# A recommender's forward pass on one core: the order of the work at its end, and the place of three loads

## The chip, the cores and the metric

The kernel runs on 1 core of one Trainium2 chip. The metric is the device time of one execution in microseconds (us). The core's engines are called by their short names: PE is TensorE's matmul, PEld its weight load, DVE is VectorE, ACT is ScalarE, POOL is GpSimd, SP is SyncE, which here only issues DMAs. POOL issues the indirect DMAs.

## The reference

For 2048 samples it sums three things: the first and second order terms of a factorization machine over 26 fields, and a network of two layers over the fields' embeddings, a title's embedding and a video's. Cut to what matters:

```python
emb = second_tables[f_idx, idx] * Xv[:, :, None]              # 2048 x 26 x 32, a gathered row each
fm_first_order = first_tables[f_idx, idx] * Xv
sum_emb = jnp.sum(emb, axis=1)
fm_second_order = 0.5 * (sum_emb * sum_emb - jnp.sum(emb * emb, axis=1))
title_emb = jnp.sum(title_table[title_feature] * title_value[:, :, None], axis=1)   # 20 words each
video_emb = video_feature @ video_W.T + video_b
deep_emb = jnp.concatenate([emb.reshape(B, F * E), title_emb, video_emb], axis=1)   # 2048 x 896
x = jax.nn.relu(deep_emb @ W1 + b1)                            # 512 wide
x = jax.nn.relu(x @ W2 + b2)                                   # 256 wide
total = fm_first_order.sum(1) + fm_second_order.sum(1) + x.sum(1) + bias[0]
```

## The kernel before

The samples are taken in 16 tiles of 128, one sample to a partition. Of each tile, most fields' rows are gathered from the table in HBM by POOL, one indirect DMA for one field (line 447). The last four fields are found on chip instead: PE multiplies one-hot matrices with the tables held in SBUF (`candidates`, lines 835 and 836; each table is there as a high part and a rest, both made from pieces that SP loads, `load_piece`), and DVE picks the right row out of the candidates (`look_up`, lines 616 and 621). From tile 2 on all four are; in the last tile only three are, and the fourth of these fields is gathered. In five tiles, the last among them, one more field's rows come by single DMAs of SP, and ACT copies them into place (`take_rows`, line 1045).

The title's embedding is a matmul too. `products` (line 798) makes the matrix of word weights, ACT copies it out of PSUM (line 999), `title` multiplies it with the title table in 49 blocks (`HI`), which the trace shows as 98 matmuls of line 810, into four groups of 32 partitions of `ptitle`. ACT copies the four groups (`title_groups`, line 1007), PE adds them up with one small matmul (`fold_title`, line 818), ACT copies the result into `xt` (line 1012). In the trace every matmul of 32-bit data of these lines counts twice.

PE turns each tile's scaled rows (`transpose`, line 888), ACT copies them to `xt`, PE does the first layer (line 898), ACT the ReLU with bias (line 1081), and PE the second layer of that tile one tile later (`second_layer`, line 866), whose sum lies in `pt[0]`. DVE adds its bias (`second_bias`, line 630), ACT sums the ReLU (line 1023).

The last tile (number 15) is cut into shares, so that its first layer can begin ahead of its last gathered rows: share 0 holds the fields 0 to 15, share 1 the fields 24 and 25, share 2 the fields 16 to 19, share 3 the fields 20 to 23. Of each, DVE scales the rows (line 674), PE turns them (`share_transposes`, line 847), ACT copies them to `xt` (`copy_share`, line 1052), and PE adds their blocks to the first layer (`share_first_layer`, line 854). Line 931 puts the second bias into PSUM, line 937 is the second layer of the last tile. The turned shares 0 and 1 lie in banks 3 and 2 of `pw`, share 2's in `pt[1]`, where the title's sums are too, and share 3's in `pt[0]`.

What sets the order: each engine runs a list written out by hand, with semaphores between the lists. PE's list for the end, which the change touches, is in words: first half of the title's blocks; turn share 0; second half of the title; turn share 1; second layer of tile 14; first layer of share 0's first two blocks; `fold_title`; first layer of its other two blocks; turn share 2; first layer of shares 1 and 2, with the bias and the turning of share 3 between or behind; first layer of share 3; second layer. ACT's list there: copy share 0, copy share 1, copy the video's part, `title_groups`, `title`, `take_rows`, `second_sum`, then copy shares 2 and 3. DVE's: two look-ups, scale share 0, the third look-up, scale share 1, `second_bias` of tile 14, scale share 2, scale share 3, the sums. The second layer of a tile waits until the look-up of the third own field has read `pt[0]`, as both use it.

At the start, SP's list issues the tables' pieces, W1, W2, the biases and the first words. From the ninth on each piece waits until DVE has split the one that was in its place (`rest_ready`). `weights_loaded` counts the W1 parts, W2, and the biases together, eight DMAs.

Of the kernel before, what the change touches and what calls it, by code (L numbers as in the profile page):

```python
# [15 lines left out]
H1, H2 = 512, 256  # L16
P = 128
# [10 lines left out]
OWN = 4  # L28
# [55 lines left out]


WORDS = 2 * GROUPS
TITLE_STAGES = [range(0, HI // 2), range(HI // 2, HI)]
FIRST_STAGES = [range(n * HI // 4, (n + 1) * HI // 4) for n in range(4)]


# [35 lines left out]
def build(nc, table, own_table, own_index, title_table, field_index, field_value, title_index, title_value, video_t, video_wt,  # L126
# [8 lines left out]
    with ctx:  # L135
# [141 lines left out]
        word_constants_loaded = sem("word_constants_loaded")  # L277
        values_loaded = sem("values_loaded")
        weights_loaded = sem("weights_loaded")
        title_loaded = sem("title_loaded")  # L280
        video_loaded = sem("video_loaded")
        index_step = sem("index_step")
# [63 lines left out]
        def _(sp):  # L346
# [41 lines left out]
            sp.dma_start(w1_sb[0:FREST, KB - 1, :], w1[(KB - 1) * P:F * E, :]).then_inc(weights_loaded, 16)  # L388
            sp.dma_start(w1_sb[TITLE, KB - 1, :], w1[F * E:(F + 1) * E, :]).then_inc(weights_loaded, 16)
            sp.dma_start(w1_sb[VIDEO, KB - 1, :], w1[(F + 1) * E:(F + 2) * E, :]).then_inc(weights_loaded, 16)  # L390
            sp.dma_start(w2_sb[:], w2.rearrange("(k p) n -> p k n", p=P)).then_inc(weights_loaded, 16)
            sp.dma_start(b1_sb[:], b1).then_inc(weights_loaded, 16)
            sp.dma_start(b2_sb[:], b2.to_broadcast([P, H2])).then_inc(weights_loaded, 16)
            sp.dma_start(bias_sb[:], bias.to_broadcast([P, 1])).then_inc(weights_loaded, 16)

            def reload_words(p):

# [9 lines left out]
            sp.wait_ge(q_written, 16)  # L407
            load_q(2, 0)
            reload_words(1)
            for n in range(EARLY, len(PIECES)):  # L410
                load_piece(n)

            def load_rows(first, last):
# [25 lines left out]
            sp.dma_start(out, total[:]).then_inc(out_written, 16)  # L439
            sp.wait_ge(out_written, 16)  # L440

        WEIGHTS = 8 * 16

        @block.gpsimd
        def _(pool):
# [16 lines left out]
        def _(dve):  # L462
# [161 lines left out]
            def second_bias(t, sums, summed, count):  # L624

                if t == 0:
                    dve.wait_ge(weights_loaded, WEIGHTS)
                dve.wait_ge(summed, count)
                dve.wait_ge(deep_ready, t + 1)
                nc.vector.tensor_tensor(h2[:], b2_sb[:], sums, ALU.add).then_inc(h2_biased, 1)  # L630
# [26 lines left out]
            def last_fields():  # L657

                t, s = TILES - 1, 1
                dve.wait_ge(squared, t + 1)  # L660
                dve.wait_ge(value_moved, TILES)
                for n, (a, b) in enumerate(SHARES):
                    f, g = a * FPB, min(b * FPB, F)
                    if n == 1:

                        look_up(t, s, OWN - 2)
                        dve.wait_ge(looked_up, looked_up_ahead(t) + OWN)
                    if n == 2:
                        second_bias(t - 1, ph2, h2_summed, t)

                    dve.wait_ge(share_gathered[n], 16 * len(share_fields(a, b)))
                    if f <= SP_FIELD < g:
                        dve.wait_ge(rows_taken, len(SP_TILES))
                    nc.vector.tensor_tensor(scaled[s][:, f * E:g * E].rearrange("p (f e) -> p f e", e=E),  # L674
                                            rows[s][:, f:g, 0:E],
                                            fvalue_p[:, f:g].unsqueeze(2).to_broadcast([P, g - f, E]),
                                            ALU.mult).then_inc(share_scaled, 1)
                nc.vector.tensor_tensor(weighted[:], rows[s][:, :, E], fvalue_p,
                                        ALU.mult).then_inc(scaled_ready, 1)
                dve.wait_ge(scaled_ready, TILES)  # L680
                nc.vector.tensor_reduce(fieldsum[s][:], scaled[s][:].rearrange("p (f e) -> p e f", e=E),
                                        AXX, ALU.add).then_inc(sums_ready, 1)
                nc.vector.tensor_reduce(first[:, t:TILES], weighted[:], AXX, ALU.add).then_inc(total_step, 1)
# [81 lines left out]
            own_one_hots(TILES - 1, 1, 2)  # L765
            look_up(TILES - 1, 1, 0)
            one_hots(PAIRS - 1, 1, [3])
            look_up(TILES - 1, 1, 1)
            last_fields()

            dve.wait_ge(squared, TILES + 2)
            dve.wait_ge(weights_loaded, WEIGHTS)
            nc.vector.tensor_tensor(sum_of_sq[:, TILES - 1:TILES], sum_of_sq[:, TILES - 1:TILES], early_squares[:],
                                    ALU.add).then_inc(total_step, 1)
            dve.wait_ge(total_step, 2)
# [11 lines left out]
        def _(pe):  # L787
# [59 lines left out]
                    last = nc.tensor.transpose(share_pt[n][0:w, k - a, :], scaled[1][:, P * k:P * k + w], ident[:])  # L847
                last.then_inc(share_transposed, 1)

            def share_first_layer(blocks, end=False):  # L850

                for m in range(KH):
                    for k in blocks:
                        last = nc.tensor.matmul(last_ph1[m], w1_sb[:, k, m * P:(m + 1) * P], xt[1][:, k, :],  # L854
                                                start=(k == 0), stop=end)
                    if end:
                        last.then_inc(last_h1_summed, 1)

            def second_layer(t, s):

                pe.wait_ge(h1_ready, t + 1)
                if 2 in own_of(t + 1):

                    pe.wait_ge(picked_ready, looked_up_ahead(t + 1) + 4)
                for k in range(KH):
                    last = nc.tensor.matmul(ph2, h1[s][:, k, :], w2_sb[:, k, :], start=(k == 0), stop=(k == KH - 1))  # L866
                last.then_inc(h2_summed, 1)

            def tile(u, s):
                t = 2 * u + s  # L870

                before_last = isinstance(t, int) and t == TILES - 2
                own = own_of(t + 1)[0:OWN - 1] if before_last else own_of(t + 1)
                ahead = isinstance(t, int) and t == 0
                if ahead:
                    pe.wait_ge(weights_loaded, WEIGHTS)
                else:
                    products(t + 1, 0)
                    second_layer(t - 1, 1 - s)
                    fold_title(t)  # L880
                    candidates(t + 1, 0)

                pe.wait_ge(scaled_ready, t + 1)
                pe.wait_ge(title_ready, t + 1)
                pe.wait_ge(h2_biased, t + 1)
                for k in range(KB):
                    n = min(P, F * E - P * k)
                    last = nc.tensor.transpose(pt[k // FPB][0:n, k % FPB, :], scaled[s][:, P * k:P * k + n], ident[:])  # L888
                    if k in (FPB - 1, KB - 1):
                        last.then_inc(transposed, 1)  # L890
                if not ahead:
                    products(t + 1, 1)

                for m in range(KH):
                    for k in range(KB):
                        if m == 0 and k in (0, FPB):
                            pe.wait_ge(xt_ready, 2 * t + (1 if k == 0 else 2))
                        last = nc.tensor.matmul(ph1[:, m, :], w1_sb[:, k, m * P:(m + 1) * P], xt[s][:, k, :],  # L898
                                                start=(k == 0), stop=(k == KB - 1))
                last.then_inc(h1_summed, 1)  # L900
                products(t + 1, 2)
                if not ahead:
                    candidates(t + 1, 1)
                products(t + 1, 3)
                for k in (2, 3):
                    if k in own:
                        candidates(t + 1, k)
                title(t + 1, TITLE_STAGES[0])
                if before_last:

                    share_transposes(0)
                title(t + 1, TITLE_STAGES[1])
                if before_last:
                    share_transposes(1)
                    second_layer(t, s)

                    pe.wait_ge(share_xt_ready, 2)

            def last_tile():

                s = 1

                share_first_layer(range(0, FPB // 2))
                fold_title(TILES - 1)
                share_first_layer(range(FPB // 2, FPB))
                pe.wait_ge(title_ready, TILES)
                share_transposes(2)
                for n, (a, b) in enumerate(SHARES[1:], 1):
                    if n == len(SHARES) - 1:

                        nc.tensor.matmul(last_ph2, ident[:], b2_sb[:], start=True, stop=False)  # L931
                        share_transposes(n)
                    pe.wait_ge(share_xt_ready, n + 1)
                    share_first_layer(range(a, b), end=(n == len(SHARES) - 1))
                for k in range(KH):
                    pe.wait_ge(last_h1_ready, k + 1)
                    last = nc.tensor.matmul(last_ph2, h1[s][:, k, :], w2_sb[:, k, :], start=False,  # L937
# [50 lines left out]
        def _(act):  # L988
# [66 lines left out]
            def tile(t):  # L1055
# [36 lines left out]
                high_parts(10, 2 * JS)  # L1092

                if t == TILES - 2:
                    copy_share(0)
                    copy_share(1)
                    nc.scalar.activation(xt[1][VIDEO, KB - 1, :], video_emb[VIDEO_OF[1], PAIRS - 1, :], ACT.Copy)
                    title_groups(t + 1)
                    title(t + 1, 1)
                else:  # L1100
                    title_groups(t + 1)

# [132 lines left out]
```

## Time and profile before

| | us |
|---|---|
| median of 3 runs | 463.94 (461.12, 463.94, 463.99) |
| profiled execution, device time | 460.91 |
| its span, first to last instruction | 459.1 |
| POOL busy, 357 instructions | 335.3 (73%) |
| PE busy, 5620 matmuls | 427.1 (93%) |
| PEld busy | 369.8 (81%) |
| DVE busy | 376.3 (82%) |
| ACT busy | 238.1 (52%) |
| granted TensorE clock, mean of the span | 0.978 |

How to read it: busy time is an average over the whole span, and the stages differ. The chain of waits is followed back from the last instruction to what released it. "issue" is time in which an engine waited for nothing that the profile shows. Of the span's chain 71% is POOL's line 447 and 23% issue. The rest lies almost wholly in the last 20 us. A start time plus a duration of one row can run a little past the start of the next, since matmuls are pipelined and their ends modelled. The granted clock is a share of full speed: 1.00 is 2.4 GHz, 0.50 is 1.2 GHz.

### The profile page before, as it was taken

What the parts mean: (1) busy time and instruction counts of PE and PEld (TensorE: products, weight loads), DVE (VectorE), ACT (ScalarE), POOL (GpSimd) and SP (SyncE); (2) the same over time, 40 slices, a digit from 0 to 9 for tenths busy, and PEclk for the clock granted to TensorE, in tenths of its full rate; (3) what the DMA queues carried; (4) which work ended last, traced back from release to release, by engine and by line L of the source; (5) the groups of instructions that cost most, each with busy time, mean ns of one, the idle gap of its engine ahead of it and who ended that gap; (6) DMA issues with size and microseconds to landing.
All of it is one profiled execution on the core that took longest, in us unless ns stands there. A gap on an engine that the chain in (4) does not pass through costs nothing.

```text
span 459.1 us, 15457 instructions
## 1 busy us (share of the span) xinstructions
PE 427.1 (93%) x5620; PEld 369.8 (81%) x5620; DVE 376.3 (82%) x639; ACT 238.1 (52%) x546; POOL 335.3 (73%) x357
## 2 busy tenths in 40 slices
PE   0589599999999999999999999999999999999977
PEld 0257489889898888989898898888889888888966
DVE  6989899887889978878988787998879798877722
ACT  1766745447183544718354471736438163652813
POOL 5777777777777777777777777777777777777770
PEclk9769979999999999999999999999999999999999
DMA  6966431211111111011112011120111111111100
GB/s 208 344 197 185 131 97 16 39 16 16 26 17 38 15 26 15 14 37 14 27 16 37 14 14 25 16 37 14 25 14 16 26 14 26 14 14 16 15 15 3
DMA packets 25451, 21.23 MB, mean 46 GB/s; under 512 B 9954, under 2 KB 24252, under 8 KB 25276
## 3 DMA queue, kind: packets, MB, share of 16 engines
q1 hardware_dynamic: 13740, 14.56, 10.5%
q0 software_dynamic: 11296, 5.99, 9.9%
q8 instruction: 16, 0.26, 0.2%
q14 instruction: 31, 0.25, 0.2%
q10 hardware_dynamic: 368, 0.16, 0.1%
HBM read 20.65 MB, written 0.02 MB: 45 GB/s over the span
## 4 chain that ended last, share of the span: by engine, by line
POOL 71%; issue 23%; PE 3%; DMA 1%; DVE 0%; POOLq 0%; ACT 0%; ACTq 0%; DVEq 0%
POOL rows L447 71%; PE pw L854 1%; DMA rows<-in_table,fslot 1%; DMA fbase<-in_field_base 0%; PE pf L937 0%; PE pt L866 0%; PE pt L810 0%; POOLq L135 0%; PE pw L847 0%; DVE scaled L674 0%; PE pf L931 0%; ACT h L1124 0%; PE pt L818 0%; ACT xt L1052 0%; PE pt L847 0%
## 5 line engine op out<-in xcount | busy, mean ns | idle before, releaser
L447 POOL DMA_INDIRECT rows<-in_table,fslot x353 | 335.1, 949 | 111.9 <-issue 108.4
L835 PE MATMUL pf<-own_high,q_hot 128*128 128x462 f32 x301 | 114.8, 381 | 0.0
L836 PE MATMUL pf<-own_rest,q_hot 128*128 128x462 f32 x301 | 112.2, 373 | 0.0
L999 ACT ACTIVATE weight<-pw 128x784 f32<-128x784 f32 x128 | 103.2, 870 | 5.3 <-PE pw L798 3.3
L898 PE MATMUL pt<-xt,w_sb 128*128 128x128 f32 x840 | 97.8, 277 | 0.4 <-ACT xt L1067 0.4
L898 PEld LDWEIGHTS pt<-xt,w_sb 128*128 128x128 f32 x840 | 94.9, 192 | 1.2 <-ACT xt L1067 0.6
L557 DVE TENSOR_TENSOR lo_hot<-lo,beside 128x2048 bf16<-128x2048 bf16 x64 | 77.8, 1216 | 0.0
L606 DVE TENSOR_TENSOR q_hot<-q_row,beside 128x896 fp32r<-128x896 f16 x43 | 46.5, 1082 | 23.3 <-PE pf L836 23.3
L835 PEld LDWEIGHTS pf<-own_high,q_hot 128*128 128x128 f32 x301 | 56.7, 188 | 9.1 <-issue 2.8
L836 PEld LDWEIGHTS pf<-own_rest,q_hot 128*128 128x128 f32 x301 | 56.7, 188 | 6.0
L621 DVE TENSOR_REDUCE rows<-picked 128x33 f32<-128x462 f32 x58 | 59.1, 1019 | 2.0
L1007 ACT ACTIVATE title_sums<-pt 128x128 f32<-128x128 f32 x16 | 4.4, 277 | 101.9 <-PE pt L810 101.9
L798 PEld LDWEIGHTS pw<-hi_part,lo_hot 60*128 60x128 bf16 x2048 | 31.2, 94 | 27.9 <-issue 11.9
L810 PE MATMUL pt<-weight,ttable 128*32 128x128 f32 x1568 | 50.5, 278 | 0.8 <-ACT weight L999 0.8
L810 PEld LDWEIGHTS pt<-weight,ttable 128*32 128x32 f32 x1568 | 44.8, 112 | 7.7 <-issue 7.6
L798 PE MATMUL pw<-hi_part,lo_hot 60*128 60x49 bf16 x2048 | 38.4, 184 | 12.8 <-DVE hi_part L560 9.4
L835 PE MATMUL pt<-own_high,q_hot 128*128 128x462 f32 x105 | 41.6, 396 | 0.0
L836 PE MATMUL pt<-own_rest,q_hot 128*128 128x462 f32 x105 | 40.2, 383 | 0.0
L555 DVE TENSOR_TENSOR hi_part<-key,beside 128x800 bf16<-128x800 bf16 x64 | 36.2, 566 | 0.5
L560 DVE TENSOR_TENSOR hi_part<-hi_part,beside 128x800 bf16<-128x800 bf16 x64 | 36.2, 566 | 0.0
L1067 ACT ACTIVATE xt<-pt 128x512 f32<-128x512 f32 x15 | 9.0, 597 | 50.3 <-PE pt L888 50.3
L1033 ACT ACTIVATE q_hot<-q_row,q_minus 128x128 fp32r<-128x128 f16 x105 | 32.3, 388 | 0.4
(133 smaller groups left out, 431.5 us busy)
## 6 DMA issues: line engine op xcount, KB each, us to landing
sp_rows<-in_table SPq DMA_DIRECT2D x640, 0.1 KB
rows<-in_table,fslot POOLq DMA_INDIRECT x353, 2.3
piece<-in_own_table SPq DMA_DIRECT2D x10, 231.0 KB
q_row<-q_rows SPq DMA_DIRECT2D x14, 128.0 KB
xt<-in_own_table SPq DMA_DIRECT2D x7, 231.0 KB
w_sb<-in_w SPq DMA_DIRECT2D x1, 1536.0 KB
h<-in_own_table SPq DMA_DIRECT2D x6, 231.0 KB, 3.8
weight<-in_video_t SPq DMA_DIRECT2D x1, 1024.0 KB, 4.8
```

The costliest lines, as they stand in the source:

```text
L447: pool.indirect_dma_start(out=rows[s][:, f, :], out_offset=None, in_=table, in_offset=bass.IndirectOffsetOnAxis(ap=fslot[s][:, f:f + 1], a ...
L555: nc.vector.tensor_tensor(by_two(hi_part[c % RING]), pairs(key2, c, W), against(W), ALU.is_equal).then_inc(hi_hot_ready, 1)
L557: nc.vector.tensor_tensor(by_two(lo_hot[c % RING]), pairs(lo2, c, P), against(P), ALU.is_equal)
L560: nc.vector.tensor_tensor(by_two(hi_part[c % RING]), by_two(hi_part[c % RING]), pairs(part_p, c, W), ALU.mult).then_inc(hots_ready, 1)
L606: nc.vector.tensor_tensor(q_hot[k % 2][:], q_row[s][:, k, :].unsqueeze(1).to_broadcast([P, JS, P]), q_of_p.unsqueeze(2).to_broadcast([P, J ...
L621: nc.vector.tensor_reduce(rows[s][:, G + k, :], picked[:].rearrange("p c e -> p e c"), AXX, ALU.add).then_inc(looked_up, 1)
L798: last = nc.tensor.matmul(pw[:, 2 * half + i, n * HI:(n + 1) * HI], lo_hot[c % RING][words_of, g, :], hi_part[c % RING][words_of, g, 0:HI] ...
L810: last = nc.tensor.matmul(ptitle[g * E:(g + 1) * E, :], ttable[:, h, :], weight[:, h, :], start=(h < FPB), stop=(h >= HI - FPB))
L835: nc.tensor.matmul(cand_p[k], hot[:, j, :], own_high[k][:, j, :], start=(j == 0), stop=False)
L836: last = nc.tensor.matmul(cand_p[k], hot[:, j, :], own_rest[k][:, j, :], start=False, stop=(j == JS - 1))
L898: last = nc.tensor.matmul(ph1[:, m, :], w1_sb[:, k, m * P:(m + 1) * P], xt[s][:, k, :], start=(k == 0), stop=(k == KB - 1))
L999: nc.scalar.activation(weight[:, :, first_item:first_item + n * GI].rearrange("p h (n i) -> p i h n", i=GI), pw[:, 2 * half:2 * half + 2, ...
```

## The change

PE's list for the end becomes: all 49 blocks of the title at once; second layer of tile 14; `fold_title`; turn share 0 and share 1; first layer of share 0, all four blocks; turn share 2; first layer of share 1; the second bias; turn share 3; first layer of share 2; first layer of share 3; second layer. ACT does the video's part, `title_groups` and `title` first, and copies shares 0 and 1 behind them. DVE does the third look-up ahead of scaling share 0. SP issues W2, the second bias and the last bias behind the first five of the later pieces, with a semaphore of their own, on which only the second layer, the second bias and the last sums wait.

```diff
-TITLE_STAGES = [range(0, HI // 2), range(HI // 2, HI)]
...
-            sp.dma_start(w2_sb[:], w2.rearrange("(k p) n -> p k n", p=P)).then_inc(weights_loaded, 16)
             sp.dma_start(b1_sb[:], b1).then_inc(weights_loaded, 16)
-            sp.dma_start(b2_sb[:], b2.to_broadcast([P, H2])).then_inc(weights_loaded, 16)
-            sp.dma_start(bias_sb[:], bias.to_broadcast([P, 1])).then_inc(weights_loaded, 16)
...
-            for n in range(EARLY, len(PIECES)):
+            for n in range(EARLY, EARLY + LATE_SLOTS):
+                load_piece(n)
+            sp.dma_start(w2_sb[:], w2.rearrange("(k p) n -> p k n", p=P)).then_inc(second_loaded, 16)
+            sp.dma_start(b2_sb[:], b2.to_broadcast([P, H2])).then_inc(second_loaded, 16)
+            sp.dma_start(bias_sb[:], bias.to_broadcast([P, 1])).then_inc(second_loaded, 16)
+            for n in range(EARLY + LATE_SLOTS, len(PIECES)):
                 load_piece(n)
...
-        WEIGHTS = 8 * 16
+        WEIGHTS, SECOND = 5 * 16, 3 * 16
...
                     if n == 1:
-
-                        look_up(t, s, OWN - 2)
                         dve.wait_ge(looked_up, looked_up_ahead(t) + OWN)
...
-            look_up(TILES - 1, 1, 1)
+            for k in range(1, OWN - 1):
+                look_up(TILES - 1, 1, k)
             last_fields()
...
-            def share_first_layer(blocks, end=False):
+            def share_first_layer(n):
 
                 for m in range(KH):
-                    for k in blocks:
+                    if n == 0:
+
+                        pe.wait_ge(share_xt_ready, 1 if m < 2 else 2)
+                    elif m == 0:
+                        pe.wait_ge(share_xt_ready, n + 1)
+                    for k in range(*SHARES[n]):
...
             def second_layer(t, s):
 
+                if isinstance(t, int) and t == 0:
+                    pe.wait_ge(second_loaded, SECOND)
...
-                title(t + 1, TITLE_STAGES[0])
-                if before_last:
-
-                    share_transposes(0)
-                title(t + 1, TITLE_STAGES[1])
-                if before_last:
-                    share_transposes(1)
-                    second_layer(t, s)
-
-                    pe.wait_ge(share_xt_ready, 2)
+                title(t + 1, range(HI))
 
             def last_tile():
 
                 s = 1
 
-                share_first_layer(range(0, FPB // 2))
+                second_layer(TILES - 2, 1 - s)
                 fold_title(TILES - 1)
-                share_first_layer(range(FPB // 2, FPB))
+
+                share_transposes(0)
+                share_transposes(1)
+                share_first_layer(0)
                 pe.wait_ge(title_ready, TILES)
                 share_transposes(2)
-                for n, (a, b) in enumerate(SHARES[1:], 1):
-                    if n == len(SHARES) - 1:
-
-                        nc.tensor.matmul(last_ph2, ident[:], b2_sb[:], start=True, stop=False)
-                        share_transposes(n)
-                    pe.wait_ge(share_xt_ready, n + 1)
-                    share_first_layer(range(a, b), end=(n == len(SHARES) - 1))
+                share_first_layer(1)
+
+                nc.tensor.matmul(last_ph2, ident[:], b2_sb[:], start=True, stop=False)
+                share_transposes(3)
+                share_first_layer(2)
+                share_first_layer(3)
...
                 if t == TILES - 2:
-                    copy_share(0)
-                    copy_share(1)
                     nc.scalar.activation(xt[1][VIDEO, KB - 1, :], video_emb[VIDEO_OF[1], PAIRS - 1, :], ACT.Copy)
                     title_groups(t + 1)
                     title(t + 1, 1)
+                    copy_share(0)
+                    copy_share(1)
```

## Rows read from the trace of the kernel before

**Rows 1.** The page, groups of instructions: count | busy us, mean ns | idle before, releaser

```profile
L447 POOL DMA_INDIRECT rows<-in_table,fslot x353 | 335.1, 949 | 111.9 <-issue 108.4
...
L836 PE MATMUL pf<-own_rest,q_hot 128*128 128x462 f32 x301 | 112.2, 373 | 0.0
```

**Rows 2.** The chain that ended last, last 20 us: start us, us, what

```profile
439.05 2.38 DMA rows<-in_table,fslot
...
442.30 0.66 PE pw L847 x4
442.95 1.65 PE pt L810 x50
...
444.83 1.73 PE pt L866 x8
446.56 1.79 PE pw L854 x16
448.35 0.34 PE pt L818 x2
...
450.66 0.11 PE pt L847
450.77 1.79 PE pw L854 x16
452.56 0.43 PE pf L931 x2
...
453.47 1.16 PE pw L854 x8
454.63 1.80 PE pf L937 x8
```

**Rows 3.** Windows: A:B us, busy of PE, PEld, DVE, ACT, POOL, granted clock, DMA share, GB/s

```profile
437.00:442.30 5.30, 2.32 (x53) 1.69 (x52) 0.74 (x2) 0.00 (x0) 4.08 (x5) 1.00 0.10 15
442.30:453.50 11.20, 10.83 (x118) 9.58 (x118) 4.62 (x9) 3.62 (x12) 3.97 (x5) 1.00 0.06 10
```

**Rows 4.** Timeline of PE: a title uncut and what follows it; the last title's first half

```profile
413.85 3.03 PE L810 MATMUL pt<-weight,ttable 128*32 128x128 f32 x98
416.80 0.58 PE L798 MATMUL pw<-hi_part,lo_hot 60*128 60x49 bf16 x32
...
437.80 1.52 PE L810 MATMUL pt<-weight,ttable 128*32 128x128 f32 x48
```

**Rows 5.** Timeline of ACT, POOL and DVE at the end: copy, last gather, scaling of shares

```profile
442.99 0.60 ACT L1052 ACTIVATE xt<-pw 128x512 f32<-128x512 f32 x1 [6.71 <-PE pw L847]
...
446.54 0.94 POOL L447 DMA_INDIRECT rows<-in_table,fslot  x1 [0.30 <-issue]
...
447.62 0.29 DVE L674 TENSOR_TENSOR scaled<-rows,beside 128x128 f32<-128x128 f32 x1 [0.60 <-DMA rows<-in_table,fslot]
...
449.35 0.29 DVE L674 TENSOR_TENSOR scaled<-rows,beside 128x128 f32<-128x128 f32 x1 [1.44 <-ACT rows L1045]
```

**Rows 6.** Timeline of PE: second layer of tiles 0, 1 and 13, fold, transposes

```profile
67.15 2.00 PE L866 MATMUL pt<-w_sb,h 128*128 128x256 f32 x8
...
93.98 1.99 PE L866 MATMUL pt<-w_sb,h 128*128 128x256 f32 x8
...
417.32 2.00 PE L866 MATMUL pt<-w_sb,h 128*128 128x256 f32 x8
...
419.24 0.41 PE L818 MATMUL pt<-title_sums,fold_sb 128*32 128x128 f32 x2
...
422.62 0.72 PEld L888 LDWEIGHTS pt<-ident,scaled 128*128 128x128 f32 x7 [0.23 <-DVE weighted L645]
```

**Rows 7.** Timeline of SP's queue: W2 issued; the pieces behind the first five

```profile
31.85 0.43 SPq L391 DMA_DIRECT2D w_sb<-in_w  x1
...
44.26 0.94 SPq L372 DMA_DIRECT2D piece<-in_own_table  x2
```

**Rows 8.** Timeline of PE in a stretch at a granted clock of 0.50

```profile
60.30 0.59 PE L836 MATMUL pt<-own_rest,q_hot 128*128 128x462 f32 x1
```

More of the change, by code:

```diff
@@ L279, in build @@
         weights_loaded = sem("weights_loaded")
+        second_loaded = sem("second_loaded")
         title_loaded = sem("title_loaded")
@@ L626, in second_bias @@
                 if t == 0:
-                    dve.wait_ge(weights_loaded, WEIGHTS)
+                    dve.wait_ge(second_loaded, SECOND)
                 dve.wait_ge(summed, count)
@@ L767, in _ @@
             one_hots(PAIRS - 1, 1, [3])
-            look_up(TILES - 1, 1, 1)
+            for k in range(1, OWN - 1):
+                look_up(TILES - 1, 1, k)
             last_fields()
             dve.wait_ge(squared, TILES + 2)
-            dve.wait_ge(weights_loaded, WEIGHTS)
+            dve.wait_ge(second_loaded, SECOND)
             nc.vector.tensor_tensor(sum_of_sq[:, TILES - 1:TILES], sum_of_sq[:, TILES - 1:TILES], early_squares[:],
@@ L848, in share_transposes @@
                 last.then_inc(share_transposed, 1)
-            def share_first_layer(blocks, end=False):
+            def share_first_layer(n):
                 for m in range(KH):
-                    for k in blocks:
+                    if n == 0:
[3 more added lines that the diff above has]
+                    for k in range(*SHARES[n]):
                         last = nc.tensor.matmul(last_ph1[m], w1_sb[:, k, m * P:(m + 1) * P], xt[1][:, k, :],
-                                                start=(k == 0), stop=end)
-                    if end:
+                                                start=(k == 0), stop=(n == len(SHARES) - 1))
+                    if n == len(SHARES) - 1:
                         last.then_inc(last_h1_summed, 1)
             def second_layer(t, s):
+                if isinstance(t, int) and t == 0:
+                    pe.wait_ge(second_loaded, SECOND)
                 pe.wait_ge(h1_ready, t + 1)
```

## The prediction

> **What bounds the kernel now.** I read the page's groups first. POOL issues 353 gathers of 949 ns, and all but 3.5 of its 111.9 us of idle time is "issue", about 0.3 us between two of them [rows 1]: POOL runs from the first gather to the last without waiting, so up to the last gathers the time is POOL's. The chain of waits says the same and then changes hands: the last gather of share 0 is issued at 439.05 and its landing starts the scaling 2.38 us later. From 442.30 on the chain is PE's, instruction behind instruction, to the last second layer, with one short wait for a copy of ACT ahead of 453.47 [rows 2]. The windows show the same from the engines' side: between 437.00 and 442.30 PE is busy for 2.32 us of 5.30, between 442.30 and 453.50 for 10.83 of 11.20 [rows 3]. So PE first stands still for share 0's rows, and then has a queue of work that nothing but PE holds up. What is late at the end is PE, and much of what it does there (half the title, the second layer of tile 14) needed no row of the last tile and could have been done in the idle time.
>
> How far PE lags over the whole run: the second layer comes every 26.83 us where nothing stops PE (67.15 to 93.98). Thirteen such periods are 348.8 us, and it took 350.2 (67.15 to 417.32), so PE waited 1.4 us in all that time. At 422.62 its transposes waited 0.23 us for scaled rows: here PE is level with the gathers [rows 6].
>
> **The change, part by part.**
>
> 1. Title uncut. The first half starts at 437.80 in both kernels. An uncut title takes 2.95 us until the next matmul starts (413.85 to 416.80), so it ends at 440.75. That takes the second half, 1.65 us, out of the busy stretch [rows 2, 4].
>
> 2. Second layer of tile 14 and the fold directly behind. The second layer took 1.73 us in the chain, the fold 0.34 [rows 2]. In another tile with this very order the fold starts 1.92 us behind the second layer [rows 6], since it is the wait for ACT's copy of the four groups; I take 1.92. The second layer writes `pt[0]`, which the third look-up must have read. DVE has that look-up moved ahead of share 0: the candidates end ahead of the title at 437.80, and DVE is idle for 4.56 us of the window there [rows 3], so it is done well ahead of 440.75 and costs nothing. Without this cover, if the look-up had stayed behind share 0's scaling, PE would wait until about 443. The fold ends at 440.75 + 1.92 + 0.34 = 443.01, above share 0's scaling (over by 442.30), so that PE no longer waits for it.
>
> 3. Shares 0 and 1 turned late. 0.66 us for share 0 from 443.01, 0.23 for share 1 (the 1.88 us from 442.95 to 444.83 less the title's 1.65) [rows 2], to 443.90. Share 1's gather is the one issued 1.25 us behind 439.05, so its rows are there near 442.7 and DVE, which no longer has a look-up in between, has scaled them by about 443. Now a new wait: the first layer of share 0 needs ACT's copy. That began 0.69 us behind the start of the turning and took 0.60 [rows 2, 5]: 443.01 + 0.69 + 0.60 = 444.30, with about 0.05 to react 444.35. Before, 3.6 us of other PE work hid this copy; now PE stands for 0.45 us. Share 1's copy follows on ACT during the first 16 matmuls and is hidden by them.
>
> 4. The rest of PE's list is the same work in another order. First layer of share 0: 1.79 + 1.97 = 3.76 us (the second of these is 450.66 less 448.35 less the fold's 0.34); turning share 2: 0.11; share 1's blocks: half of 1.79, 0.90; bias 0.43; turning share 3: 0.11; share 2's blocks 0.89 [rows 2]. From 444.35 that makes 448.11 for the turning of share 2, 449.55 for share 3's, and 450.55 for the first layer of share 3.
>
> 5. Do the rows come in time? Share 2 was scaled from 447.62 for 0.29 and waited for its DMA, so 447.91 at the earliest: 0.2 us ahead of 448.11. Share 3's last gather is issued at 446.54; with the 2.38 us of share 0's last it lands at about 448.9 [rows 2]. Before, the scaling waited until 449.35 for ACT's copy of the SP field, which stood in ACT's list behind the fold; now the fold is at 443 and that copy is done near 445. Scaling then ends near 449.3, 0.25 us ahead of 449.55 [rows 5]. Share 3 gets turned one stage ahead of its use, so ACT's copy (0.3) hides beside share 2's blocks (0.89), where before PE stood for it. Both margins are small: later landings by 0.5 us would cost up to that. So PE stays the bound, by a hair.
>
> 6. Behind it nothing changes: 1.16 and 1.80 us of matmuls, ReLU, last sum, store. DVE's sums need share 3, which comes no later than before, and the squares on ACT stay under the second layer.
>
> The sum: share 3's first layer starts at 450.55 instead of 453.47, 2.9 us earlier [rows 2]. Bounds: nothing at all if PE comes to 437.80 late by as much as it idled before; 3.1 us if the fold takes 1.73 rather than 1.92.
>
> 7. W2 and two biases behind five pieces. The three issues, some 1.4 us, leave SP's list near 31.85 and go to where SP waited for pieces to be split, ahead of 44.26 [rows 7]. The five pieces are issued about 1.4 us earlier. Who gains? ACT's copies of the first two stood behind its own work, not behind their DMA, and POOL's row shows no wait that a load could shorten. W2 is first read by the second layer at 67.15 [rows 6], more than 20 us behind its new issue. Cost 0; bounds: 0.3 us either way, one gap between gathers more or less, for 0.5 MB then moves beside later gathers. I take 0.
>
> Profiled execution: 460.91 − 2.9 = 458.0, span 459.1 − 2.9 = 456.2. The profiled execution lies 3.0 us under the median of the three runs; I carry the same difference over: 463.94 − 2.9 = 461.0, 0.6% faster. A change under 1% (4.6 us) is about what a measurement of this kernel cannot tell from none.
>
> **Rivals.**
>
> A. *The level of the runs.* Two of three runs are near 464, one and the profiled one near 461. That spread is as large as my gain. With the gain and a median on the lower level: 461.1 − 2.9 = 458.2, over 1% faster on paper. For it: of four executions two were low. Against it: nothing in the change picks the level. Chance 0.17.
>
> B. *PE comes late to the end.* Before, an idle stretch of 3.0 us (439.3 to 442.3) swallowed a late PE; the new list has 0.45 us. Early on PE ran at a granted clock of 0.50, where a 462 column matmul took 0.59 us against 0.373 [rows 1, 8]. In runs where such stretches last some 8 us longer, PE loses about 0.37 × 8 = 3 us, gets 1.4 back while it waits for gathers, and arrives 1.6 us late: before feels nothing, after loses 1.6 of its 2.9. That gives 462.6; at 3.0 us late the gain is gone, 463.9. If the runs near 464 are such runs this is the likeliest case; but the same swallowing speaks against an early delay as their cause. Chance 0.25.
>
> C. *Slower: the clock falls in the tail.* The new list has several short waits in a row: 0.45 us for the copy, and near ones at shares 2 and 3. If the granted clock fell to 0.50 at the first, the some 9 us of PE work left would take up to 0.59/0.373 − 1 = 0.58 times longer, 5.3 us more: 461.0 + 5.3 = 466.3, slower than before by 0.5%; if it fell already in the title (15 us of work left) it is 8.7 us, 469.7, 1.2% slower. It decides from 2.9/0.58 = 5 us of PE work at the low clock on. Against it: the clock was 1.00 through the idle 3.0 us of before and behind them [rows 3]. The Trainium skill, TensorE: Matmul & The Clock Gate, "A second HAM failure mode: psum-queue depth-cycling", says that many small idle times between groups of matmuls can make the clock swing to the low level; the trace shows no such swing behind one longer idle time, and by that rule the end would be this rival's. Chance 0.04, half of it over 1%.
>
> D. *POOL slower.* The end rides on 353 gathers one behind the other, so anything that slows them counts in full. W2 now flies beside other gathers. To lose the gain takes 2.9 us on the gathers of one stretch, three times their idle of 0.3 for some ten of them; no row shows that. Chance 0.04, 464.
>
> **Numbers.** Forecast 461.0, chance 0.50: with the margins of step 5 its own range is 460.4 to 461.8. With A below (to 457.6, for 3.1 us and a little spread) and B above (to 464.3) the range is 457.6 to 464.3. Faster by over 1%: 0.17 (A). Slower by over 1%: 0.03. Within 1%: 0.80.
>
> **What the profile after would show.** Step 1: 98 matmuls of line 810 in one row at 437.8, PE without an idle of 3 us near 440. Step 2: the second layer at 440.8, the look-up at 438. Step 3: ACT's copy of share 0 from 443.7, and a PE wait of near 0.45 us for it. Step 5: share 3's scaling no longer released by ACT, and before 449.5. The sum: the first layer of share 3 near 450.6. Step 7: W2 issued near 37, everything from 60 to 437 as before. Wrong if PE waits for DVE at a share for over 0.5 us, if the second layer waits for the look-up, or if the last gather is not at 446.5.

## The result, and the profile after

The changed kernel takes 459.01 us (median of 8 runs, 458.04 to 459.90), the kernel before 462.92 us (8 runs, 461.12 to 464.75). The ratio is 0.991, with a 95% interval from 0.989 to 0.993: 3.9 us less, where I had forecast 2.9 less. The direction and the range held. But the gain is a third larger than its sum, and the interval (3.1 to 5.0 us) leaves my 2.9 out. The two profiled executions hide this: 459.83 after against 460.91 before, only 1.1 us.

The chain of waits of the changed kernel, its last 18 us (start us, us, what):

```profile
440.83 3.37 DMA rows<-in_table,fslot
...
444.32 0.70 DVE scaled L674
445.02 0.04 issue
445.07 0.67 PE pw L848 x4
445.74 0.02 issue
445.76 0.61 ACT xt L1053
446.37 0.04 issue
446.41 3.84 PE pw L860 x32
450.25 0.11 PE pt L848
450.36 0.89 PE pw L860 x8
451.25 0.43 PE pf L932 x2
451.68 0.11 PE pt L848
451.79 1.79 PE pw L860 x16
453.58 1.80 PE pf L938 x8
```

And the timelines of PE and POOL ahead of and beside it (start us, us, engine, line):

```profile
439.67 3.03 PE L811 MATMUL pt<-weight,ttable 128*32 128x128 f32 x98
442.63 1.99 PE L874 MATMUL pt<-w_sb,h 128*128 128x256 f32 x8
444.55 0.41 PE L819 MATMUL pt<-title_sums,fold_sb 128*32 128x128 f32 x2
...
448.32 0.94 POOL L449 DMA_INDIRECT rows<-in_table,fslot  x1 [0.30 <-issue]
```

What answers to [rows 2, 4]: the title is one row of 98 matmuls, second layer and fold stand ahead of the turning of share 0, and the last 16 matmuls of the first layer (shares 2 and 3) run without the wait that stood ahead of 453.47.

These two executions can't be compared by their ends, because POOL issued its last gather at 446.54 before [rows 5] and at 448.32 after. All 14 profiles of this study have that last issue somewhere between 446.1 and 448.3. Nearly all of that spread arises in the first 75 us: from the 55th gather's issue to the last it is 372.3 to 372.6 us in all twelve profiles that have all the gathers. It does not go with the edits. So I read every profile from the last gather's issue to the end of the span. Before that was 12.56 us (459.1 − 446.54), after it is 9.68 (458.0 − 448.32). By this measure the profiled pair shows a gain of 2.9 us, as in my sum. So the missing part of the gain may come from executions of the kernel before that look otherwise than the one I had read.

### The profile page after: what moved, and what is told of

Same layout as the page of the kernel before. It is cut to its first block, busy times and chain, and to the rows that moved or that the text cites. A ratio compares the mean times of both kernels' runs of the same rounds, so it can differ in the third digit from the quotient of the medians.

```text
span 458.0 us, 15457 instructions
## 1 busy us (share of the span) xinstructions
PE 427.1 (93%) x5620; PEld 368.8 (81%) x5620; DVE 376.4 (82%) x639; ACT 237.7 (52%) x546; POOL 336.0 (73%) x357
## 4 chain that ended last, share of the span: by engine, by line
POOL 72%; issue 24%; PE 2%; DMA 1%; DVE 0%; POOLq 0%; ACT 0%; ACTq 0%; DVEq 0%
POOL rows L449 72%; PE pw L860 1%; DMA rows<-in_table,fslot 1%; DMA fbase<-in_field_base 0%; PE pf L938 0%; POOLq L134 0%; DVE scaled L674 0%; PE pw L848 0%; ACT xt L1053 0%; PE pf L932 0%; ACT h L1125 0%; PE pt L848 0%; DVE fslot L474 0%; DVE fslot L470 0%; DVE scaled L472 0%
## 5 line engine op out<-in xcount | busy, mean ns | idle before, releaser
L645 DVE TENSOR_TENSOR scaled<-rows,beside 128x832 f32<-128x832 f32 x15 | 15.3, 1021 | 23.2 <-DMA rows<-in_table,fslot 23.2
```

## The experiments

Where no other base is named, an edit is one against the kernel before. "The end" is the time from the last gather's issue to the end of the span.

**Which half of the change.** The new order with the old loads, and the old order with the new loads. The edit of the first, against the changed kernel:

```diff
+            sp.dma_start(w2_sb[:], w2.rearrange("(k p) n -> p k n", p=P)).then_inc(second_loaded, 16)
             sp.dma_start(b1_sb[:], b1).then_inc(weights_loaded, 16)
+            sp.dma_start(b2_sb[:], b2.to_broadcast([P, H2])).then_inc(second_loaded, 16)
+            sp.dma_start(bias_sb[:], bias.to_broadcast([P, 1])).then_inc(second_loaded, 16)
...
-            sp.dma_start(w2_sb[:], w2.rearrange("(k p) n -> p k n", p=P)).then_inc(second_loaded, 16)
-            sp.dma_start(b2_sb[:], b2.to_broadcast([P, H2])).then_inc(second_loaded, 16)
-            sp.dma_start(bias_sb[:], bias.to_broadcast([P, 1])).then_inc(second_loaded, 16)
```

> The new order of the end with W2 and the two biases loaded where the kernel before loads them. Theory END (all of the gain lies in the end, and my sum was short because share 0's rows land later in most executions than in the one I read, which costs the kernel before in full and the new one only beyond its 0.7 us of PE work in hand): 3.7 to 4.1 us faster than before, as fast as the whole change. Rival LOADS (the 1 us above my 2.9 comes from the start, through POOL's gaps beside fewer loads): 2.9 us faster, 1 us slower than the whole change.

Measured: 458.52 us against 463.56 of before, ratio 0.990 (0.988 to 0.992). That is 5.0 us by the medians, 3.6 to 5.7 by the interval. One of its six runs took 461.25 us, at a mean clock of 0.992, and no profile shows why.

The second has the three loads and their semaphore of the change, and nothing else of it.

> The end as before, only W2 and the two biases are loaded behind five pieces. END: no difference from before, within 0.3 us. LOADS: 1 us faster than before.

Measured: 463.23 us, ratio 1.000 (0.998 to 1.001). And the changed kernel beside them on the same chip:

> The changed kernel once more, beside the others on the same chip. Both theories: 3.9 us faster than before (3.1 to 5.0).

Measured: 458.84 us, ratio 0.989 (0.987 to 0.991), 4.7 us by the medians. So all of the gain lies in the end and the moved loads are worth nothing that can be measured: the theory LOADS falls. END has the place right and the reason wrong. It supposed that share 0's rows land later in most executions of the kernel before, and in all six profiles with the old order DVE began 2.4 to 2.6 us behind their last issue, as in the one I had read. The kernel with the old end and moved loads gave the real clue. Its end took 14.24 us (460.9 − 446.66), not 12.56. Its PE timeline, and the windows (A:B us; busy of PE, PEld, DVE, ACT, POOL; granted clock, DMA share, GB/s):

```profile
442.46 0.92 PE L850 MATMUL pw<-ident,scaled 128*128 128x128 f32 x4 [2.98 <-DVE scaled L677]
443.31 3.08 PE L813 MATMUL pt<-weight,ttable 128*32 128x128 f32 x50
```

```profile
439.50:442.50 3.00, 0.04 (x1) 0.04 (x1) 0.78 (x2) 0.00 (x0) 2.39 (x3) 1.00 0.15 17
442.50:443.00 0.50, 0.50 (x4) 0.48 (x4) 0.50 (x1) 0.00 (x0) 0.20 (x2) 0.72 0.07 16
443.00:446.10 3.10, 3.10 (x52) 2.48 (x50) 1.23 (x3) 0.60 (x1) 2.49 (x3) 0.50 0.18 22
446.10:450.00 3.90, 3.90 (x28) 3.42 (x25) 0.62 (x2) 0.85 (x3) 1.20 (x2) 1.00 0.07 9
```

PE stood idle for 2.98 us, just as long as in the profile I had predicted from, and behind it the granted clock fell to 0.50, that is 1.2 GHz. The window of the idle time itself still shows 1.00: in this profile and the two that follow, the stretch at 0.50 begins 0.3 to 1.2 us after PE has started again. In the chain the title's second half took 3.00 us where it had taken 1.65 [rows 2], and the turning of share 0 took 0.92 instead of 0.66: 1.6 us of the 1.7 by which the ends differ. The profile I had predicted from was one in which the clock stayed up.

**How often it falls.** The kernel before, unchanged, was profiled in two more executions.

> The kernel before, one more look at the clock of its tail. CLOCK: if the clock falls in most executions, this one shows 0.50 somewhere between 442 and 446 with a chance of about 0.7, and then some 14.2 us from the last gather's issue to the end instead of 12.6.

> The kernel before, a third look at the clock of its tail. CLOCK: with a chance of about 0.7 a stretch at 0.50 between 442 and 446, and the end some 14.2 us behind the last gather's issue.

Both show it. The first:

```profile
438.56 1.52 PE L810 MATMUL pt<-weight,ttable 128*32 128x128 f32 x48
442.95 0.66 PE L847 MATMUL pw<-ident,scaled 128*128 128x128 f32 x4 [2.87 <-DVE scaled L674]
443.54 3.12 PE L810 MATMUL pt<-weight,ttable 128*32 128x128 f32 x50
```

Ends of 14.02 us (461.3 − 447.28) and 14.15 us (460.8 − 446.65), with times of 463.14 and 462.59 us. So in three of four profiles with the old end the clock falls, and costs 1.5 to 1.7 us. None of the six profiles with the new end and its look-up in place (the changed kernel twice, the old loads, the early bias, the late turning, one gather less) shows a clock other than 1.00 between 437 and 450.

Four profiles are few, but every run has its mean granted clock on record. Where a profile shows the clock up in the tail, the mean of its span is 0.977 to 0.978, or 0.993. Where it shows a fall, the mean is 0.973 to 0.974, or 0.989. The large step between the pairs lies in the first 60 us (0.84 to 0.85 there, or 0.95 to 0.97). The small one, 0.004, is the fall itself: some 3.4 us at 0.50 (442.7 to 446.1 in the windows above) in 460. Sorted by these values, within 0.001, of the 49 runs of the kernel before that ran beside the experiments 33 had fallen and 9 had not; 7 lie between, at 0.982 or 0.985, and can't be sorted. On the chip with the most of both kinds the medians are 463.1 us for 14 fallen runs and 461.7 for 8 others. All 32 runs of the five kernels with the new end and its look-up in place have the higher values. So the clock falls in about four of five executions of the kernel before. This sorting rests on the 14 profiles, which all obey it.

**Filling the idle time.** If the clock is what is missing, the kernel before must get faster by doing more work, in its old order:

```diff
                 title(t + 1, TITLE_STAGES[0])
                 if before_last:
+                    pe.wait_ge(picked_ready, looked_up_ahead(t + 1) + 3)
+                    for _ in range(6):
+                        nc.tensor.matmul(last_ph2, ident[:], b2_sb[:], start=True, stop=True)
```

> The kernel before, with six idle matmuls (ident by b2, 256 columns, 0.43 us each) put behind the title's first half, where PE stood idle for 3 us; nothing reads what they write, and the order is otherwise that of before. Theory CLOCK (in most executions of the kernel before, TensorE's clock falls to 0.50 behind that idle time and costs 1.6 us on the title's second half; the change gains this beside its 2.9): 1 to 1.6 us faster than before though it does more work, and a clock of 1.00 in the tail. Rival ORDER (the gain is the order alone): no faster than before, within 0.3 us.

Measured: 461.92 us against 462.83, ratio 0.998 (0.996 to 0.999). That is 1.1 us faster by the ratio, between 0.4 and 1.9, and 0.9 by the medians. Its PE timeline and window:

```profile
439.63 2.86 PE L912 MATMUL pf<-b_sb,ident 128*128 128x256 f32 x12
442.64 0.65 PE L847 MATMUL pw<-ident,scaled 128*128 128x128 f32 x4
443.23 1.72 PE L810 MATMUL pt<-weight,ttable 128*32 128x128 f32 x50
```

```profile
442.00:446.00 4.00, 3.85 (x63) 2.98 (x62) 2.46 (x4) 1.36 (x4) 3.09 (x4) 1.00 0.17 20
```

The clock stays at 1.00, the title's second half is back at 1.72 us, and the end is 12.59 us. ORDER predicted no difference and is outside the interval. The clock is confirmed: 11 of its 12 runs have the mean clock of an execution without a fall (the other, 0.981, can't be sorted). Its average worth, 1.1 us of 1.6, fits the kernel before beside it, which had fallen in 14 of 22 runs that can be sorted.

**One part alone: the title uncut.** Everything else in the order of before.

```diff
-                title(t + 1, TITLE_STAGES[0])
+                title(t + 1, range(HI))
                 if before_last:
-
                     share_transposes(0)
-                title(t + 1, TITLE_STAGES[1])
-                if before_last:
                     share_transposes(1)
```

> The kernel before with one part of the change: all 49 title blocks ahead of the turning of share 0, the rest in the order of before. CLOCK: 1.65 us for the half title moved into the idle time plus 1 to 1.6 us because only 1.5 us of idle time are left, 2.6 to 3.2 us faster. ORDER: 1.6 us faster.

Measured: 464.95 us against 462.83, ratio 1.005 (1.003 to 1.007). It is slower by 2.1 us, and both expectations missed even the sign. The profile tells why:

```profile
438.83 3.02 PE L810 MATMUL pt<-weight,ttable 128*32 128x128 f32 x98
444.48 0.66 PE L847 MATMUL pw<-ident,scaled 128*128 128x128 f32 x4 [2.62 <-DVE scaled L674]
446.36 0.30 PE L847 MATMUL pw<-ident,scaled 128*64 128x128 f32 x1 [1.23 <-DVE scaled L674]
446.50 3.08 PE L866 MATMUL pt<-w_sb,h 128*128 128x256 f32 x8
449.37 2.51 PE L854 MATMUL pw<-xt,w_sb 128*128 128x128 f32 x16
```

Three things took the gain away. Share 1 is not scaled yet, since DVE does the third look-up ahead of it. The title's second half used to cover that, and now PE waits 1.23 us. Share 0's rows come later: its turning begins 4.50 us behind its last gather's issue at 439.98, before it was 3.25 (439.05 to 442.30, [rows 2]). And the two idle times are followed by a stretch at 0.50: the second layer's 8 matmuls take 2.92 us in the chain instead of 1.73, the next 16 take 2.30 instead of 1.79. From the turning's start to the second layer's it is 2.18 us instead of 2.53. The sum is 1.25 − 0.35 + 1.19 + 0.51 = 2.6 us, and the ends differ by 2.6 (15.13 against 12.56). That is against an execution of before with its clock up; against one with a fallen clock the ends differ by 1.0 (15.13 against 14.1). The 2.1 us of the medians is against a mixture, and four of the seven runs here have a mean clock of 0.971, lower than the profiled one's 0.989, so they lost more than it shows. The title's move alone doesn't pay. Which of its companions would be enough no run shows, except that the look-up is needed, as follows.

**One part undone: the look-up.** Against the changed kernel:

```diff
-            for k in range(1, OWN - 1):
-                look_up(TILES - 1, 1, k)
+            look_up(TILES - 1, 1, 1)
...
                     if n == 1:
+                        look_up(t, s, OWN - 2)
```

> The changed kernel with one part undone: DVE does the third look-up behind the scaling of share 0 again. The second layer of tile 14 then waits for it, until about 0.8 us behind share 0's scaling; second layer, fold, and the copy of the title come after that and share 0's turning behind them: 2.5 to 3 us slower than the changed kernel. Rival (the second layer has slack): no difference.

Measured: 463.04 us, ratio to the kernel before 1.000 (0.999 to 1.003). That is over 4 us slower than the changed kernel (ratios 0.989 and 0.991); one step of the change undone takes back all of it. The profile shows more than the expected 2.5 to 3 us of wait. The second layer starts 6.42 us behind the title (437.60 to 444.02), in the changed kernel 2.96: 3.5 us, since share 0's rows, and with them the scaling ahead of the look-up, were late here too (DVE began at 442.58, 3.79 us behind their last issue at 438.79). The rest is again the clock, which is 0.50 from 444.5 to 447.8. From the second layer's start to the turning of share 0 it is 3.87 us instead of 2.44, another 1.4. In the chain the second layer takes 3.30 us:

```profile
443.19 0.70 DVE picked L618
444.02 3.30 PE pt L874 x8
447.32 0.57 PE pt L819 x2
```

**One part undone: share 3 turned early.** Against the changed kernel:

```diff
-                share_transposes(3)
                 share_first_layer(2)
+                share_transposes(3)
                 share_first_layer(3)
```

> The changed kernel with one part undone: share 3 is turned behind the first layer of share 2, so that PE waits for ACT's copy again. From the chain of before (0.35 us of wait and 0.26 us more for the first layer of share 3 behind a wait) 0.6 us slower than the changed kernel. Rival (share 3's copy is hidden anyway): no difference.

Measured: 459.02 us, ratio to before 0.992 (0.990 to 0.994). By the medians it can't be told from the changed kernel, which was not beside it on that chip. The profile decides: the end is 10.40 us instead of 9.68, and the chain has the wait for the copy back, with 0.89 and 1.16 us for what is one row of 1.79 in the changed kernel:

```profile
450.37 0.89 PE pw L860 x8
...
451.41 0.28 ACT xt L1053
...
451.74 1.16 PE pw L860 x8
```

So this part is worth 0.6 to 0.7 us (the changed kernel's two ends are 9.68 and 9.84), as expected here: 0.35 of wait and 0.26 more for a first layer that starts behind a wait. The prediction had counted the wait and left out the 0.26.

**Who is late at share 0.** One gather less in the last tile, in both kernels:

```diff
-                for f in share_fields(a, b):
+                for f in share_fields(a, b)[n == 0:]:
```

> The kernel before without the last tile's gather of field 0 (its row in the sum is a stale one); all later gathers are issued 1.25 us earlier, PE's work is the same. The end hangs on share 0's landing: 1.25 us faster than before, and up to 1.6 us more where the idle time, 1.7 us now instead of 3.0, no longer lets the clock fall.

> The changed kernel without that same gather (its row is a stale one). If PE comes to share 0 no earlier than its rows do (my step 2): at most 0.3 us faster than the changed kernel, 459.0 to 458.7. Rival (the rows are the bound, by the late landing of share 0): 0.9 to 1.25 us faster.

Measured: the kernel before 460.57 us against 463.37, ratio 0.994 (0.991 to 0.996), 2.8 us faster (1.9 to 4.0) for 1.25 us of gather. Its idle time is down to 1.64 us, the title's second half takes 1.65 in the chain, and all five runs have the mean clock of an execution without a fall: the surplus over 1.25 is the clock. The changed kernel 458.26 us, ratio 0.989 (0.986 to 0.991), about the changed kernel's own 0.989 and 0.991. By the medians of different chips it is 0.6 to 0.75 us faster, more than the expected 0.3 and less than the rival's 0.9, so the profiles have to decide. From the title's start to the end of the span it takes 18.20 us, the changed kernel 18.33 and 18.48. So an earlier share 0 is worth 0.1 to 0.3 us: PE all but sets the end there, as step 2 had it.

**Better than both.** The matmul of the second bias goes where PE waits for ACT's copy of share 0. Against the changed kernel:

```diff
                 share_transposes(1)
+                nc.tensor.matmul(last_ph2, ident[:], b2_sb[:], start=True, stop=False)
                 share_first_layer(0)
...
-                nc.tensor.matmul(last_ph2, ident[:], b2_sb[:], start=True, stop=False)
```

> The changed kernel with the matmul of the second bias (0.43 us of PE in the chain) put between the turning of share 1 and the first layer of share 0, where PE waits about 0.65 us for ACT's copy. END, with PE as the bound behind share 0: 0.4 us faster than the changed kernel, and share 3's turning then has no more than 0.2 us in hand. Rival (the rows of share 2 or 3 are the bound there): no faster than the changed kernel.

Measured: 457.93 us against 458.84 of the changed kernel beside it and 463.56 of before; ratio to before 0.988 (0.986 to 0.990). The intervals of the two overlap, and 0.9 us by the medians is more than the 0.43 there is to gain. The end is 9.33 us instead of 9.68 to 9.84, as the expected 0.4, and the bias is out of the chain:

```profile
444.75 3.84 PE pw L860 x32
448.59 0.11 PE pt L848
448.70 0.89 PE pw L860 x8
449.59 0.11 PE pt L848
449.70 1.79 PE pw L860 x16
```

This version has the lowest median here.

## Why the prediction was right or wrong

**What bounds.** Right. POOL's gathers set the time up to the last tile, PE behind them, and the whole gain lies in PE's list for the end (old loads: the full gain; old end: none).

**Step 1** (title ends 2.95 us after its start): right, 439.67 to 442.63 is 2.96. Alone it is a loss, which the step did not say; it named the cover of the look-up only for the second layer.

**Step 2** (1.92 + 0.34, no wait for share 0): 1.92 and 0.34 as said. But PE did wait for share 0: the fold is over at 444.89 and the turning starts at 445.07, released by DVE's scaling, 0.2 us late. The other profiles of the new end show 0.17 to 0.25, or nothing. The look-up's cover was right, and dear: without it 4 us.

**Step 3**: from the start of share 0's turning to its first layer I had 0.69 + 0.60 + 0.05 = 1.34 us, and it is 1.34 (445.07 to 446.41). PE stands idle for some 0.6 of them rather than 0.45, since the turning of share 1 overlaps with share 0's. One thing was off: share 0's rows were taken to be scaled from 2.5 us behind their last issue. In all seven profiles with the title uncut and no gather left out they came about 1 us later: here DVE began 3.5 us behind that issue (440.83 to 444.32), in the others up to 3.8. I had 0.7 us of PE work in hand there, so it cost only the 0.2 us of step 2.

**Steps 4 to 6**: the work of step 4 took 0.07 us more than said (the first layer of share 0 is 3.84, not 3.76). Step 6 said that nothing changes and had 1.16 us for the first layer of share 3; without a wait ahead of it this takes 0.26 us less. Share 3 was scaled from 450.72, released by its DMA and no longer by ACT, 0.67 us ahead of its turning at 451.68, so with more in hand than the 0.25 I had.

**Step 7** (loads worth 0): right, within the −0.5 to 0.8 us that the interval of that run leaves.

**The sum against the profiled execution** came out at 2.9 us, and that is partly luck. The first layer of share 3 started 13.01 us behind the title's start (439.67 to 452.68), where steps 1 to 5 gave 12.75 (437.80 to 450.55): 0.26 us late, by the rows of share 0 and the longer first layer. The 0.26 that step 6 left out made up for it.

**The step that failed is the carry from that execution to the median**: "The profiled execution lies 3.0 us under the median of the three runs; I carry the same difference over". The difference was no constant of the chip. Some 1.6 us of it were, as far as the later runs show, a cost of the very idle time that the change removes, so it must not be carried over. An execution of the kernel before with a fallen clock has an end of 14.1 us against 9.7, so the change gains some 4.4 us on it, and 2.9 on the others. With 33 falls in 42 that gives 4.1, and 3.9 was measured. (The clocks of the eight runs behind the 462.92 are not on record, so this takes the share of falls from the other runs.) On the chip where 12 of 13 runs had fallen the same sum gives 4.3, and 4.7 was measured (4.2 to 6.1 by the interval). The forecast of 461.0 lies 2.0 us above the 459.01 for two reasons of equal size: the gain was 1.0 us larger, and the level was 1.0 us lower, since the median of my three runs was 463.94 and that of eight is 462.92. The second is chance.

**The rivals.** C had the right mechanism in the wrong kernel. I asked whether the clock would fall in the new tail and took the 1.00 of [rows 3] as evidence against it. That was one execution of a kernel in which it falls in about four of five. What came of C is that the short waits of the new list, of 0.6 us and less, never brought the clock down in 32 runs. The Trainium skill, TensorE: Matmul & The Clock Gate, "HAM oscillation — how this bites in real kernels", says that a wait for data between groups of matmuls, when it is long enough, puts the clock back to the low level, so that the next group starts at it. Three profiles of the old end agree with it (0.50 behind 2.87 to 2.98 us idle), one does not (1.00 behind 2.98). Had I allowed for a fall in the kernel before as well, the gain would have been 2.9 + 1.6 us for such executions. A, the level of the runs, was treated as chance; some 1.6 of its 3 us were probably this clock, though none is on record for its three runs. B's late PE was not seen: the last title starts 8.60 to 8.74 us ahead of the last gather's issue in all twelve profiles with all the gathers. D did not happen: the old-end kernel with new loads is as fast as before.

## What to carry to other kernels

An idle stretch of TensorE can cost twice: its own length, and then a stretch at half clock over the work behind it, in some executions and not in others. When the runs of a kernel spread by more than the change is worth, look at the granted clock behind each idle time in more than one profile before the spread is called noise. And parts of a reordering can be worth less than nothing alone: each moved block had been somebody's cover.

## What the runs showed of the hardware

A gather's landing may be held up by the engines' own instructions. The queue named "instruction" moved one packet of 16 KB in the window from the last issue of share 0 to its scaling in the changed kernel, and none in the same window of the kernel before (DMA queues: kind, packets, MB, share; the first two lines are the window 440.83 to 444.3 after, the last is 439.05 to 442.3 before):

```profile
q0 software_dynamic: 96, 0.05, 14.9%
q8 instruction: 1, 0.02, 1.7%
```

```profile
q0 software_dynamic: 96, 0.05, 10.1%
```

In the six profiles with the old order this packet moves 4.3 to 5.2 us behind share 0's last issue. In the seven with the title uncut it moves 1.1 to 1.4 us behind it, among share 0's gathers, which then take 3.3 to 3.7 us to be there instead of 2.3 to 2.5. That PE gets to a point of its program earlier would explain the packet's move; it isn't shown. With one gather less in the changed kernel the packet moves 2.4 us behind share 0's last issue, 1.1 behind share 1's. Share 0's rows landed normally and the gather behind them, share 1's, came late instead:

```profile
443.35 0.22 DVE L674 TENSOR_TENSOR scaled<-rows,beside 128x64 f32<-128x64 f32 x1 [1.44 <-DMA rows<-in_table,fslot]
```

It was issued at 439.85, 3.5 us earlier. The delay stays with the packet and not with the share, which speaks for the packet as its cause; no run moved the packet by itself, so that stays argued.
